# A fused attention and expert kernel: four projections as sums of half-precision halves, waits and queue entries reordered, the choice of rows spread over chunks, the loop over expert pairs unrolled

## The chip, the cores and the metric

The kernel runs on one core of a Trainium2 chip. The metric is the time of one execution on the device in microseconds (us). The core has a matrix engine (PE; PEld is its weight load), a vector engine (DVE), a scalar engine (ACT), GpSimd (POOL) and a queue-issuing engine (SP). DVEq, ACTq, POOLq and SPq stand for transfers that an engine issues. PSUM is the memory that PE writes to, SBUF the working memory.

## The reference

32 sequences of 256 tokens with 256 features pass through a gated cross-attention with 16 heads and then through a mixture of 8 experts, two for each token, at most 1280 tokens for an expert.

```python
x = x + tanh(g_xattn[0]) * xattn(layernorm(x), ctx_1024, ctx_1024, Wq, bq, Wk, bk, Wv, bv, Wo, bo)
x = x + tanh(g_ffn[0]) * ffn(layernorm(x), router_w, wg, wu, wd)

def xattn(query, key, value, ...):
    q, k, v = split(query @ Wq + bq), split(key @ Wk + bk), split(value @ Wv + bv)
    weights = softmax(einsum('bhqd,bhkd->bhqk', q, k) / sqrt(16))
    return merge(weights @ v) @ Wo + bo

def ffn(x, router_w, wg, wu, wd):
    probs = softmax(x @ router_w.T)
    topw, topi = top_k(probs, 2); topw = topw / (topw.sum(-1) + 1e-6)
    # each expert keeps its capacity = 1280 tokens of largest weight
    g, u = disp @ wg, disp @ wu
    eo = (silu(g) * u) @ wd
    # each token adds weight * eo of its experts
```

## The kernel before

**Attention** (`attention`, line 122) is a software pipeline over the 32 sequences. `run` (line 89) calls `step(i, r, turn)` of every engine for i from -1 to 36: ten steps written out, a hardware loop of 7 trips with 3 steps each, and the last steps written out. In one step PE works on several sequences at once: it makes the key projection of sequence i, the row-maximum scores and the value projection of i-1 (`LAG_B`), the scores for the exponentials and the products with the values of i-2 (`LAG_C`), the output projection of i-4 (`LAG_D`), the router logits of i-5 (`LAG_E`), and the query projection of i+1. A step is cut into 8 slots t; at the start of each, PE makes `key_scores(t)` and `scores(t)` (lines 569 and 554); then comes what hangs on t: keys at 1, values at 3, router and output projection at 5 (lines 647 and 656), the transposes of the normalized rows `z` at 6 (line 526), the query projection at 7 (line 671).

The keys and values are already made of halves: a float32 operand is split into a float16 high part (ACT) and a float16 low part (DVE or POOL), and three float16 products (high·high, high·low, low·high) are summed in PSUM. The query and output projections (lines 671 and 656) multiply float32 operands, and PE carries each of these out as two instructions, so 4 products are 8 instructions.

The other engines follow the same slots. ACT takes the exponential of each slot (line 748), copies `zT`, `z2T`, adds biases and normalizes. DVE takes the row maximum of each slot (`mx`, line 918), the moments of the rows, the half splits, and `x1` (line 956), which is the attention's result plus the input. POOL makes `ql`, `kl` (low parts), `an` (line 474, the normalized attention output), `xb`, and small row scales. SP issues nearly all transfers in an order written by hand (lines 326 to 415): among them the stacks of q and k (`qa`, `ka`), which put high and low parts side by side in the partitions, the round trip of the softmax sums through memory (`den`, `rec`, `rinv`, `rb`), the outputs, and the next inputs. Semaphores tie the engines together; every engine works its list in order.

**Start.** All engines wait for twelve input transfers at once (`const_in`); then ACT makes the gate and the high parts, DVE three scaled constants and the low parts, and only then the first rows are normalized. POOL fills rows of `ka` with a constant (line 479, 6 memsets).

**Experts** (`experts`, line 1016). `pair(j)` works two experts; `all_pairs` (line 1142) writes out pair 0, runs pairs 1 and 2 in a hardware loop, and writes out pair 3. An expert has 5 chunks q of 256 rows. For each chunk PE makes `up` four times (m = 0 to 3, 24 products each, line 1334), the transposes of the next chunk's rows (`ps_z`, line 1318, after m = 1), and `down` of the previous chunk (48 products, line 1348, also after m = 1). ACT makes `sg` and `hh`, DVE `hs` and `hl`. POOL gathers rows by an indirect transfer (line 1220) and adds results to the output by another (line 1236): per chunk first `gather` for the chunk after next, then `scatter` of the previous chunk; the scatters wait for each other. DVE weighs the results (`weigh`, `y`, line 1641, at m = 2) and makes the low parts of the next expert's weights (`split_low`, line 1632) at m = 3 of chunks 0, 1 and 2.

Beside the products, the rows of the next expert are chosen in numbered turns, up to four per chunk (`turn_of`): ten rounds of counting (DVE `mask` and `cnt`, PE sums of line 1267), then places, then `slot_rhs` (`hits` and `rhs`, lines 1524 and 1529), four groups `hot` (line 1539) each with 16 small products on PE (`slot_sums`, line 1288), and the row indices (`slot_indices`, line 1543). In a chunk, turn 0 stands in the middle of `down`, turn 1 behind it, turn 2 after `up` of m = 2, turn 3 after `up` of m = 0 of the next chunk.

## Time and profile before

| What | us |
|---|---|
| median of 3 runs | 1441.63 |
| lowest and highest | 1437.59, 1441.93 |
| the profiled execution's own time | 1446.32 |
| its span, first to last instruction | 1444.6 |
| PE busy | 1291.9 (89%) |
| DVE busy | 1020.8 (71%) |
| ACT busy | 709.1 (49%) |
| POOL busy | 479.8 (33%) |

In the profile PE is busy through attention (up to about 640 us), has a gap until about 750 us, in which the last sequences drain and the first expert's rows are chosen, and is busy again to the end. A matmul's duration in the rows overlaps its neighbours, so the time between two starts tells more than the duration of one. The small offset between span and time lies around the first and last instruction.

### The profile page before, as it was taken

What the parts mean: (1) busy time and instruction counts of PE and PEld (TensorE: products, weight loads), DVE (VectorE), ACT (ScalarE), POOL (GpSimd) and SP (SyncE); (2) the same over time, 40 slices, a digit from 0 to 9 for tenths busy, and PEclk for the clock granted to TensorE, in tenths of its full rate; (3) what the DMA queues carried; (4) which work ended last, traced back from release to release, by engine and by line L of the source; (5) the groups of instructions that cost most, each with busy time, mean ns of one, the idle gap of its engine ahead of it and who ended that gap; (6) DMA issues with size and microseconds to landing.
All of it is one profiled execution on the core that took longest, in us unless ns stands there. A gap on an engine that the chain in (4) does not pass through costs nothing.

```text
span 1444.6 us, 34790 instructions
## 1 busy us (share of the span) xinstructions
PE 1291.9 (89%) x12560; PEld 971.4 (67%) x12560; DVE 1020.8 (71%) x1898; ACT 709.1 (49%) x1162; POOL 479.8 (33%) x575
## 2 busy tenths in 40 slices
PE   3899999999999999973179999999989999999995
PEld 2455555556666655542168888888878888888884
DVE  1787877777777777726878787877857788685441
ACT  2477777777777777752033233433323333333331
POOL 5133344444444344322012332333333333332222
PEclk9899999999999999985579999999999999999998
DMA  3245545444454545334123232232322323221112
GB/s 109 75 106 133 137 123 138 140 141 141 140 140 137 139 139 134 105 128 103 62 85 81 34 93 60 60 89 33 94 59 56 89 34 92 58 40 33 31 24 22
DMA packets 156370, 131.33 MB, mean 91 GB/s; under 512 B 32736, under 2 KB 143200, under 8 KB 156256
## 3 DMA queue, kind: packets, MB, share of 16 engines
q1 hardware_dynamic: 139744, 107.67, 26.4%
q0 software_dynamic: 15360, 21.31, 9.0%
q8 instruction: 76, 1.25, 0.4%
q10 hardware_dynamic: 1152, 0.79, 0.2%
q14 instruction: 38, 0.31, 0.1%
HBM read 71.38 MB, written 28.70 MB: 69 GB/s over the span
## 4 chain that ended last, share of the span: by engine, by line
PE 39%; DVE 9%; issue 3%; ACT 1%; DMA 0%; POOL 0%; DVEq 0%; ACTq 0%; POOLq 0%
PE ps_y L1348 12%; PE ps_g L1334 12%; PE ps_u L1334 12%; DVE hl L1648 1%; DVE hs L1668 1%; PE ps_i L1288 1%; DVE mask L1466 1%; ACT sg L1435 1%; DVE hits L1524 1%; DVE hot L1539 1%; PE ps_z L1318 1%; DVE cnt L1471 1%; DVE wl L1591 1%; DVE y L1641 0%; ACT wh L1404 0%
## 5 line engine op out<-in xcount | busy, mean ns | idle before, releaser
L918 DVE TENSOR_REDUCE mx<-ps_s 128x4 f32<-128x1024 f32 x256 | 312.3, 1220 | 113.8 <-PE ps_s L554 113.6
L1435 ACT ACTIVATE sg<-ps_g 128x512 f32<-128x512 f32 x160 | 95.3, 596 | 425.2 <-PE ps_u L1334 425.2
L748 ACT ACTIVATE pT<-ps_k 128x1024 f32<-128x1024 f32 x256 | 260.3, 1017 | 79.2 <-PE ps_k L569 78.8
L1236 POOL DMA_INDIRECT out_rows<-y,sidx x80 | 135.6, 1695 | 428.1 <-issue 157.3
L1668 DVE SCALAR_TENSOR_TENSOR hs<-ps_u,sg 128x512 f32<-128x512 f32 x160 | 110.2, 689 | 157.1 <-ACT sg L1435 156.5
L1348 PE MATMUL ps_y<-wh,hh 128*128 128x256 f16 x640 | 175.3, 274 | 6.5 <-DVE hl L1648 6.5
L1334 PE MATMUL ps_g<-zh,wh 128*128 128x256 f16 x640 | 176.4, 276 | 3.7 <-issue 2.4
L1334 PE MATMUL ps_g<-zh,wl 128*128 128x256 f16 x640 | 176.2, 275 | 2.3 <-issue 2.3
L1334 PE MATMUL ps_u<-zh,wh 128*128 128x256 f16 x640 | 176.2, 275 | 0.0
L1334 PE MATMUL ps_g<-zl,wh 128*128 128x256 f16 x640 | 176.1, 275 | 0.0
L1334 PE MATMUL ps_u<-zl,wh 128*128 128x256 f16 x640 | 176.1, 275 | 0.0
L1334 PE MATMUL ps_u<-zh,wl 128*128 128x256 f16 x640 | 176.1, 275 | 0.0
L1348 PE MATMUL ps_y<-wh,hl 128*128 128x256 f16 x640 | 175.2, 274 | 0.0
L1348 PE MATMUL ps_y<-wl,hh 128*128 128x256 f16 x640 | 175.2, 274 | 0.0
L583 PE MATMUL ps_v<-pT,va 128*32 128x256 f32 x2048 | 139.2, 390 | 1.1 <-ACT pT L748 1.1
L1220 POOL DMA_INDIRECT got<-rows,gidx x80 | 84.7, 1059 | 107.4 <-DVE sidx L1561 58.5
L1424 ACT CAST hh<-hs 128x512 f16<-128x512 f32 x160 | 98.1, 613 | 33.6 <-DVE hs L1668 33.6
L554 PE MATMUL ps_s<-ka,qa 48*128 48x256 f16 x1024 | 99.9, 273 | 15.2 <-DVE mx L918 6.7
L569 PE MATMUL ps_k<-qa,ka 49*128 49x256 f16 x1024 | 101.7, 277 | 12.7 <-ACT pT L748 9.8
L1648 DVE TENSOR_TENSOR hl<-hs,hh 128x512 f16<-128x512 f32 x160 | 109.3, 683 | 1.6
L503 POOL TENSOR_TENSOR ve<-mv,eps_sb 128x2 f32<-128x2 f32 x32 | 6.3, 196 | 274.5 <-DVE mv L975 274.5
L569 PEld LDWEIGHTS ps_k<-qa,ka 49*128 49x128 f16 x1024 | 29.4, 94 | 90.5 <-issue 46.4
(177 smaller groups left out, 2628.9 us busy)
## 6 DMA issues: line engine op xcount, KB each, us to landing
xt<-in_x SPq DMA_DIRECT2D x32, 256.0 KB, 4.1
cT<-in_ctx SPq DMA_DIRECT2D x32, 256.0 KB, 2.9
qa<-qh SPq DMA_DIRECT2D x128, 64.0 KB
ka<-kh SPq DMA_DIRECT2D x128, 64.0 KB, 2.6
xr<-in_x SPq DMA_DIRECT2D x32, 256.0 KB, 2.7
rb<-rinv SPq DMA_DIRECT2D x32, 256.0 KB
out_rows<-x SPq DMA_DIRECT2D x32, 256.0 KB, 2.3
rows<-zr SPq DMA_DIRECT2D x32, 256.0 KB, 2.5
```

Of the source, the lines that this page charges most:

```text
L554: last = nc.tensor.matmul(ps_s[:, a * 512 + c * S:a * 512 + (c + 1) * S], qa[rB][lo:lo + KROWS, t, c * P:(c + 1) * P], ka[rB][lo:lo + KROW ...
L569: last = nc.tensor.matmul(ps_k[:, a * 512 + c * S:a * 512 + (c + 1) * S], ka[rC][lo:lo + KROWS + 1, t, c * P:(c + 1) * P], qa[rC][lo:lo + ...
L583: last = nc.tensor.matmul(ps_v[g // 2][32 * j:32 * j + 32, (g % 2) * S:(g % 2 + 1) * S], va[:, rr, g % 2, c, value_slot(s), :], pT[:, (s / ...
L748: nc.scalar.activation(pT[:, t % NPT, :, :, :].rearrange("p a c q -> p (a c q)"), ps_k[:], ACT.Exp, scale=SM_SCALE / M_SCALE).then_inc(p_d ...
L918: nc.vector.tensor_reduce(mx[:, t // 4, :, :, t % 4].rearrange("p c a -> p a c"), ps_s[:].rearrange("p (a c k) -> p a c k", a=KC, c=TC), A ...
L1236: nc.gpsimd.indirect_dma_start(out=out_rows, out_offset=bass.IndirectOffsetOnAxis(ap=sidx[ep][:, t:t + 1], axis=0), in_=y[par][:, c, :], i ...
L1334: last = nc.tensor.matmul(bank[:, h * CS:(h + 1) * CS], w[:, a:a + P], zz[:, c, :], start=(k == 0), stop=(k == len(terms) - 1))
L1348: last = nc.tensor.matmul(ps_y[par][:, c * D:(c + 1) * D], hx[:, f, c * P:(c + 1) * P], w[:, a:a + D], start=(k == 0), stop=(k == len(term ...
L1424: nc.scalar.copy(hh[par][:, 2 * m:2 * m + 2, :], hs[m % 2][:]).then_inc(hh_done, 1)
L1435: nc.scalar.activation(sg[m % 2][:], ps_g[m % 2][:].rearrange("p (c q) -> p c q", c=2), ACT.Silu, scale=1.0 / (Z_SCALE * W_SCALE)).then_in ...
L1648: nc.vector.tensor_tensor(hl[par][:, 2 * m:2 * m + 2, :], hs[m % 2][:], hh[par][:, 2 * m:2 * m + 2, :], ALU.subtract).then_inc(hl_done, 1)
L1668: nc.vector.scalar_tensor_tensor(out=hs[m % 2][:], in0=ps_u[m % 2][:].rearrange("p (c q) -> p c q", c=2), scalar=H_SCALE / (Z_SCALE * W_SC ...
```

## The change

1. **Attention, numbers.** The query and output projections become sums of halves as well: 12 float16 products instead of 4 float32 ones each. New operands: `wqh`, `wql`, `woh`, `wol` (made once); `zTh` (ACT, in place of `zT`) and `zTl` (DVE, new); `anh` (ACT, new, slot 3) and `anl` (POOL, new, behind `kl`).
2. **Attention, order.** On PE the transposes of `z` stand ahead of the value products of slot 6. On DVE `x1` stands ahead of the row maximum of slot 6, `zTl` behind it. On SP the stack of `kl` stands ahead of the two output transfers.
3. **Start.** Each weight has its own semaphore; the first rows are normalized and transposed before the constants are awaited. The 6 memsets of `ka` move from POOL to DVE, ahead of all else on it.
4. **Experts.** No loop: four pairs written out. `weigh` moves from DVE (m = 2) to ACT (m = 3). `rhs` moves from DVE to POOL, between the gather and the scatter of chunk 2. `slot_sums` and `slot_indices` come one turn later than before, the hot groups stay. `split_low` stands at (chunk, m) = (1, 3), (3, 1), (3, 3).

```diff
-            sp.dma_start(cT[:, 0, :, :], token_rows(ctx_t, 0, S)).then_inc(c_in[0], 16)
-            for dst, src in ((wq_sb, dram["wq"]), (wk_sb, dram["wk"]), (wv_sb, dram["wv"]), (wo_sb, dram["wo"]),
-                             (rt_sb, dram["router"])):
+            weights(0, wq_sb, dram["wq"])
             sp.dma_start(cT[:, 0, :, :], token_rows(ctx_t, 0, S)).then_inc(c_in[0], 16)
+            weights(1, wk_sb, dram["wk"])
...
-                if isinstance(i, int) and i == -1:
-                    for n in range(NBUF):
-                        for a in range(KC):
-                            nc.gpsimd.memset(ka[n][HROWS * a + 32:HROWS * (a + 1), :, :],
...
+                if active(i, LAG_D):
+                    pool.wait_ge(anh_done, i - LAG_D + 1)
+                    nc.gpsimd.tensor_tensor(anl[:], an[:], anh[:], ALU.subtract).then_inc(anl_done, 1)
...
-                        pe.wait_ge(an_done, bD + 1)
+                        pe.wait_ge(anl_done, bD + 1)
                         free(p_out, P_USES, P_O)
                         for c in range(TC):
                             for kc in range(KC):
-                                last = nc.tensor.matmul(ps_p[:, c * D:(c + 1) * D], an[:, kc, c * P:(c + 1) * P],
-                                                        wo_sb[:, kc, :], start=(kc == 0), stop=(kc == KC - 1))
+                                for n, (v, w) in enumerate(terms(anh, anl, woh, wol)):
...
-                        pe.wait_ge(x_out, uses(i, X_USES, X_Z) + 1)
+                        pe.wait_ge(zTh_done, i + 2)
                         free(p_out, P_USES, P_Q)
+                        products = [(w, zTh, c) for c in range(KC) for w in (wqh, wql)] + [(wqh, zTl, c) for c in range(KC)]
...
+                                if v is zTl and m == 0 and c == 0:
+                                    pe.wait_ge(x_out, uses(i, X_USES, X_Z) + 1)
...
+                    if t == 3 and active(i, LAG_D):
+                        act.wait_ge(an_done, i - LAG_D + 1)
...
+                        nc.scalar.copy(anh[:], an[:]).then_inc(anh_done, 1)
...
+            for n in range(NBUF):
+                for a in range(KC):
+                    nc.vector.memset(ka[n][HROWS * a + 32:HROWS * (a + 1), :, :], -M_SCALE).then_inc(mrow_set, 1)
+            dve.wait_ge(mrow_set, KC * NBUF)
...
+LOW_AT = ((1, 3), (3, 1), (3, 3))
...
-            pair(0)
-            with eng.Fori(1, E // 2 - 1) as j:
+            for j in range(E // 2):
                 pair(j)
-            pair(E // 2 - 1)
...
+            def slot_values(e):
+                pool.wait_ge(hits_done, e + 1)
...
+                nc.gpsimd.tensor_tensor(rhs[:], hits[:], tok_v[:].unsqueeze(2).to_broadcast([P, T, HI]),
+                                        ALU.mult).then_inc(rhs_done, 1)
...
+                    if q == 2 and later(e):
+                        slot_values(e + 1)
...
-                elif ROUNDS + 3 <= n < ROUNDS + 3 + OHG:
-                    slot_sums(e, n - ROUNDS - 3)
+                elif ROUNDS + 4 <= n < ROUNDS + 4 + OHG:
+                    slot_sums(e, n - ROUNDS - 4)
...
+            def weigh(nn, par):
+                act.wait_ge(y_mm, nn + 1)
+                act.wait_ge(wsc_done, nn + 1)
...
+                    last = nc.scalar.activation(y[par][:, c, :], ps_y[par][:, c * D:(c + 1) * D], ACT.Copy,
+                                                scale=wsc[nn % 3][:, c, :])
...
+                        if m == 3 and due(nn):
+                            weigh(nn - 1, 1 - par)
...
-                        if m == 2 and due(nn):
-                            weigh(nn - 1, 1 - par)
...
-                        if m == 3 and q < PREP and later(e):
-                            split_low(e + 1, 1 - ep, q)
+                        if (q, m) in LOW_AT and later(e):
+                            split_low(e + 1, 1 - ep, LOW_AT.index((q, m)))
```

How the lists move on three engines (names as in the text above; `REGISTER_ALU` and `ISA` rows are bookkeeping).

DVE in attention, slots 5 to 7 of the third step in the loop body, before:

```order
L964 RECIPROCAL rec<-den 128x32
L913 REGISTER_ALU
L918 TENSOR_REDUCE mx<-ps_s 128x2x2
L951 REGISTER_ALU
L954 REGISTER_ALU
L956 SCALAR_TENSOR_TENSOR x_1<-ps_p,g_tanh,xb 128x512
L913 REGISTER_ALU
L918 TENSOR_REDUCE mx<-ps_s 128x2x2
L968 BN_STATS st<-x_1 128x6 x2
```

and now:

```order
L1020 RECIPROCAL rec<-den 128x32
L967 REGISTER_ALU
L970 REGISTER_ALU
L972 SCALAR_TENSOR_TENSOR x_1<-ps_p,g_sc,xb 128x512
L977 REGISTER_ALU
L982 TENSOR_REDUCE mx<-ps_s 128x2x2
L1025 SCALAR_TENSOR_TENSOR zTl<-ps_x,zTh 128x512
L977 REGISTER_ALU
L982 TENSOR_REDUCE mx<-ps_s 128x2x2
L1036 BN_STATS st<-x_1 128x6 x2
```

`x1` has moved ahead of the maximum of slot 6, and `zTl` is new between the maxima of slots 6 and 7.

SP in attention, from the stack of the high key parts to the next input, before:

```order
L324 DMA ka<-kh 16x8x256 x4
L383 DMA out_rows<-x_0 128x2x256
L386 DMA rows<-zr 128x2x256
L324 DMA ka<-kl 16x8x256 x2
L401 DMA rinv<-rec 128x32
L407 DMA xr<-in_x 128x2x256
L414 DMA rb<-rinv 128x1x512
```

and now:

```order
L343 DMA ka<-kh 16x8x256 x4
L343 DMA ka<-kl 16x8x256 x2
L407 DMA out_rows<-x_0 128x2x256
L410 DMA rows<-zr 128x2x256
L420 DMA rinv<-rec 128x32
L426 DMA xr<-in_x 128x2x256
L433 DMA rb<-rinv 128x1x512
```

The last key stack is issued two transfers earlier; nothing is added or dropped.

POOL in the experts, chunks 1 to 3 of an expert (with what each waits for), before:

```order
L1236 DMA out_rows<-y0,sidx0 8320x256 [waits y_done,added]
L1236 DMA out_rows<-y0,sidx0 8320x256 [waits added]
L1220 DMA got0<-rows,gidx1 128x264 [waits z_mm,wsc_done]
L1220 DMA got0<-rows,gidx1 128x264
L1236 DMA out_rows<-y1,sidx1 8320x256 [waits y_done,added]
L1236 DMA out_rows<-y1,sidx1 8320x256 [waits added]
```

and now:

```order
L1303 DMA out_rows<-y1,sidx1 8320x256 [waits added]
L1287 DMA got1<-rows,gidx1 128x264 [waits z_mm,wsc_done]
L1287 DMA got1<-rows,gidx1 128x264
L1312 TENSOR_TENSOR rhs<-hits,tok_v 128x1280 [waits hot_used,hits_done]
L1303 DMA out_rows<-y0,sidx1 8320x256 [waits y_done,added]
L1303 DMA out_rows<-y0,sidx1 8320x256 [waits added]
L1287 DMA got0<-rows,gidx0 128x264 [waits z_mm,wsc_done,idx_done]
```

`rhs` stands on POOL behind two scatters of the chunk before and two gathers.

## Rows read from the trace of the kernel before

**Rows 1.** Windows of the trace, in the experts: stretch, us, busy time and instructions by engine, clock
```profile
1075.00:1100.00 25.00, 20.25 (x163) 16.87 (x162) 14.41 (x34) 7.27 (x12) 5.53 (x4) 0.86 0.14 24
1350.00:1375.00 25.00, 25.00 (x232) 22.45 (x230) 10.03 (x19) 7.37 (x14) 6.64 (x6) 1.00 0.20 35
```

**Rows 2.** Timeline of PE in attention: start, us, instruction, idle before
```profile
302.71 0.28 PE L632 MATMUL ps_p<-wvh,ch 128*128 128x256 f16 x1
...
304.13 0.39 PE L569 MATMUL ps_k<-qa,ka 49*128 49x256 f16 x4
...
307.44 1.97 PE L656 MATMUL ps_p<-wo_sb,an 128*128 128x256 f32 x8
309.35 0.39 PE L569 MATMUL ps_k<-qa,ka 49*128 49x256 f16 x4
...
312.30 1.99 PE L671 MATMUL ps_p<-zT,wq_sb 128*128 128x256 f32 x8 [0.20 <-ACT zT L738]
```

**Rows 3.** Waits of the SP queue, 300 to 500 us: total, times, longest
```profile
SPq L306 <- DVE qh L925: 10.8, 11, 1.3
```

**Rows 4.** Timeline of ACT: the query bias that opens steps 4, 16, 17 and 31
```profile
86.83 0.84 ACT L729 ACTIVATE q<-ps_p,bq_sb 128x256 f32<-128x256 f32 x2 [1.16 <-PE ps_p L671]
...
314.40 0.84 ACT L729 ACTIVATE q<-ps_p,bq_sb 128x256 f32<-128x256 f32 x2 [1.31 <-PE ps_p L671]
...
332.64 0.84 ACT L729 ACTIVATE q<-ps_p,bq_sb 128x256 f32<-128x256 f32 x2 [1.23 <-PE ps_p L671]
...
589.04 0.84 ACT L729 ACTIVATE q<-ps_p,bq_sb 128x256 f32<-128x256 f32 x2 [1.16 <-PE ps_p L671]
```

**Rows 5.** Timeline of POOL and ACT in one attention step
```profile
318.27 1.28 POOL L474 TENSOR_TENSOR an<-u,rb 128x512 f32<-128x512 f32 x1 [0.42 <-PE ps_p L615]
...
321.83 0.58 ACT L738 COPY z2T<-ps_x 128x512 f32<-128x512 f32 x1
...
329.90 0.59 ACT L738 COPY zT<-ps_x 128x512 f32<-128x512 f32 x1 [0.78 <-PE ps_x L526]
```

**Rows 6.** Timeline of the start: first row moments, first key product
```profile
13.72 0.75 DVE L894 BATCH_NORM_STATS2 st<-xt 128x6 f32<-128x256 f32 x2
...
24.50 0.37 PE L615 MATMUL ps_p<-ch,wkh 128*128 128x256 f16 x1 [1.02 <-ACT q L729]
```

**Rows 7.** Groups of instructions by line: busy us, mean ns of one, idle before
```profile
L479 POOL MEMSET ka<- 32x2048 f16 x6 | 10.8, 1808 | 0.3
L1524 DVE TENSOR_TENSOR hits<-je_x,slot_j 128x1280 f16<-128x1280 f16 x8 | 11.9, 1484 | 0.0
L1614 DVE SCALAR_TENSOR_TENSOR zl<-ps_z,zh 128x512 f16<-128x512 f32 x40 | 27.3, 682 | 0.1
L465 POOL TENSOR_TENSOR ql<-q,qh 128x512 f16<-128x512 f32 x32 | 37.1, 1159 | 79.0 <-DVE qh L925 79.0
L498 POOL TENSOR_TENSOR xb<-xr,bo_g 128x512 f32<-128x512 f32 x11 | 19.0, 1731 | 0.0
```

**Rows 8.** Timeline of PE as attention drains
```profile
637.37 3.76 PE L656 MATMUL ps_p<-wo_sb,an 128*128 128x256 f32 x8
```

**Rows 9.** Waits of PE in the experts, 740 to 1445 us: total, times, longest
```profile
PE ps_i L1288 <- DVE hot L1539: 7.5, 7, 1.2
PE ps_y L1348 <- DVE hl L1648: 6.5, 7, 2.8
PE ps_g L1334 <- issue: 4.8, 2, 2.4
```

**Rows 10.** Timeline of ACT, POOL and PE around chunk 2 of the second expert
```profile
850.36 0.59 ACT L1435 ACTIVATE sg<-ps_g 128x512 f32<-128x512 f32 x1
...
851.46 1.61 POOL L1236 DMA_INDIRECT out_rows<-y,sidx  x1 [6.13 <-DVE y L1641]
...
859.45 1.17 POOL L1220 DMA_INDIRECT got<-rows,gidx  x1 [0.30 <-issue]
...
862.25 0.65 PE L1288 MATMUL ps_i<-rhs,hot 128*64 128x20 f16 x16 [1.04 <-DVE hot L1539]
```

More of the change, by code:

```diff
@@ L155, in attention @@
         g_tanh = sb("g_tanh", [P, 1])
+        g_sc = sb("g_sc", [P, 1])
         descend = sb("descend", [P, E])
@@ L170, in attention @@
         z = sb("z", [P, TC, D])
-        zT = sb("zT", [P, KC, S])
+        zTh = sb("zTh", [P, KC, S], F16)
+        zTl = sb("zTl", [P, KC, S], F16)
         cT = sb("cT", [P, NBUF, KC, S])
@@ L198, in attention @@
         an = sb("an", [P, KC, S])
+        anh = sb("anh", [P, KC, S], F16)
+        anl = sb("anl", [P, KC, S], F16)
         x1 = [sb(f"x1_{n}", [P, TC, D]) for n in range(NBUF)]
@@ L228, in attention @@
         const_in = sem("const_in")
+        w_in = [sem(f"w_in{n}") for n in range(4)]
         const_pool = sem("const_pool")
@@ L377, in step @@
                     stack(ka[r], 1, kh, k_stack)
+                if active(i, 0):
+                    sp.wait_ge(kl_done, i + 1)
+                    alone(sp)
+                    stack(ka[r], 2, kl, k_stack)
                 if active(i, LAG_E):
@@ L964, in step @@
                         nc.vector.reciprocal(rec[:], den[:]).then_inc(rec_done, 1)
+                    if t == 6 and active(i, -1):
+                        dve.wait_ge(zTh_done, i + 2)
+                        if active(i, 0):
+                            dve.wait_ge(p_mm, uses(i - 1, P_USES, P_Q) + 1)
+                        nc.vector.scalar_tensor_tensor(out=zTl[:], in0=ps_x[:].rearrange("p (c q) -> p c q", c=KC),
+                                                       scalar=PA_SCALE, in1=zTh[:], op0=ALU.mult,
+                                                       op1=ALU.subtract).then_inc(x_out, 1)
+                        if not due(i + 1):
+                            low_part(1)
+                            scaled_constants()
+                            low_part(2)
+                            low_part(3)
                     if t == 7 and active(i, LAG_D):
@@ L1075, in experts @@
         zl = [sb(f"zl{n}", [P, KC, CS], F16) for n in range(2)]
-        wsc = [sb(f"wsc{n}", [P, CH, 1]) for n in range(2)]
+        wsc = [sb(f"wsc{n}", [P, CH, 1]) for n in range(3)]
         sg = [sb(f"sg{n}", [P, 2, CS]) for n in range(2)]
@@ L1446, in _ @@
             all_pairs(act, pair)
+            weigh(E * CHUNKS - 1, 1)
         @block.vector
```

153 lines of the change are left out of this document (90 added, 63 removed).

## The prediction

> **What bounds the kernel now.** The slices of the page show two long stretches with PE busy nine tenths or more and a gap between them. So the question in each stretch is what stands between PE's products, and in the gap what chain runs on.
>
> Attention first, in the timeline of PE. A settled step lasts 332.64 - 314.40 = 18.24 us; from the query bias of step 4 to that of step 31 are 27 steps in 589.04 - 86.83 = 502.2 us, 18.6 us each, so some are longer [rows 4]. In the settled part PE stands still only 0.20 us a step, ahead of the query projection [rows 2]. But beside PE runs a second list nearly as full: SP waits for `qh` 10.8 us over 11 steps, 0.98 us a step [rows 3]. If PE's step became shorter by more than that, SP's transfers would set the step.
>
> In the experts PE is full as well: a clean stretch of 25 us holds 232 matmuls [rows 1]. Its holes are three [rows 9]: 7.5 us in 7 waits for `hot`, 6.5 us in 7 waits for `hl`, 4.8 us in 2 waits for nothing that is shown. The last lie where the hardware loop jumps back: that stretch has 163 matmuls instead of 232 and a mean granted clock of 0.86, between the 1.2 and 2.4 GHz levels [rows 1].
>
> **The projections.** The value projection is what the two others become, 12 half-precision products: 304.13 - 302.71 = 1.42 us from its start to the next slot [rows 2]. The output projection now takes 309.35 - 307.44 = 1.91 us, and the query projection, of the same 8 instructions, as much [rows 2]. Each saves 0.49 us. The wait of 0.20 us goes too, if `zTh` is early, as the transposes now stand ahead of the value products. PE alone would give 0.49 + 0.49 + 0.20 = 1.18 us a step.
>
> What is added lies beside this. ACT has `anh` (some 0.5 us) in slot 3: it can start when `z2T` ends, 322.4, and `an` ends at 319.55, 2.9 us earlier [rows 5]. POOL then makes `anl`, about 1.16 us like `ql` [rows 7], to 324.1; PE's output projection starts at 325.8 in this step, so 1.6 us are spare. `zTl` costs DVE 0.68 us like `zl` [rows 7]. `zT` starts at 329.90 [rows 5]; the transposes come 1 us earlier now, so `zTh` ends near 329.7 and `zTl` near 330.4, while PE, at the query projection from about 330.3, has 0.44 us of `zTh` products first. DVE's step grows to about 15.0 us of work, ACT's to 14.7: both under 17. I cost these at nothing; if that cover went, each 0.1 us would cost 2.7 us over 27 steps.
>
> SP is late next. The reordered stack of `kl` moves no work off SP, it only lets the next step's scores start earlier; SP can give back the 0.98 us that it waits, no more. So a step becomes about 17.3 us, and I take 0.98, not 1.18: **27 x 0.98 = 26.5 us**. The bounds: 0.5 us a step if the queue's issues grow longer as steps close up, 1.18 if they shrink.
>
> At the ends of the pipeline: three early steps have the faster query projection alone, one of them at the half clock, 1.2 + 0.5 + 0.5 = **2.2 us**. In the drain the output projection takes 3.76 us at the half clock [rows 8] against an estimated 12 x 0.21 = 2.6; but `anh` and `anl` come into the chain, 1.7 us. Of the four, those with an early `an` gain 1.1 and the others about nothing: **1.5 us** in all.
>
> **The start.** The first row moments start at 13.72, the first key product at 24.50 [rows 6]. The change puts six memsets of 2048 elements on DVE ahead of the moments. No row shows DVE doing one. POOL takes 1.81 us for it; DVE's `hits` take 1484 ns for 1280 elements, 2.37 us for 2048 [rows 7]. Between them I take 2.1 us, 12.6 us in all, so the moments start at 13.4, hardly earlier than now. From there: `z` until 17.5, transposes until 18.7, `zTh` until 19.3, then DVE one after the other `zTl`, `wkl`, the scaled constants (1.4 us now), `wvl`, `wol`, to 23.5, and only then the first key product: **0.9 us** saved (2.6 with POOL's price, nothing with 2.37).
>
> The Trainium skill bears on this: VectorE: DVE Perf Modes, section on zero memsets issued as uint32, says that a memset takes one cycle per element whatever its type, so half precision brings nothing; by its clock of 0.96 GHz that is 2.13 us each, an estimate, and the start would gain 0.9 us as above. If it did not hold, the rival of the fast fill below would be the case.
>
> **The experts.** The loop: 69 matmuls are missing from the stretch with the jump [rows 1], at 25/232 us each **7.4 us**; I take all of it, since pairs 0 and 3 are written out and show no such hole. The `hl` waits: without the last, 6.5 - 2.8 = **3.7 us** in six [rows 9]. They come where DVE has four turns of counting, `weigh` and a low part of weights in one chunk; two of the three leave it.
>
> The `hot` waits become something else. `slot_sums` come one turn later, so `hot` is early, but they also need `rhs`, which is now POOL's, behind two scatters and two gathers. In chunk 2 of the second expert: ACT's `sg` of m = 3 starts at 850.36 [rows 10]; behind it `hh` and then `weigh` with 0.84 us, as the two activations in [rows 4], so `y` is ready at 852.2, where the scatter starts 0.9 us later, at 853.1 instead of 851.46 [rows 10]. All behind it shifts by 1.7 us: the second gather ends at 862.3 instead of 860.6 (859.45 + 1.17) [rows 10]. `rhs` has 1280 elements; at the rate of `ql`, 1159 ns for 512 [rows 7], that is 2.9 us, to 865.3. PE was free at 861.2 (862.25 less the wait of 1.04) [rows 10], now makes `up` first, 2.6 us, and is there at 863.85. It waits 1.45 us instead of 1.04: 7 x 0.41 = **2.9 us lost**. The bounds: at the rate of `xb`, 1731 ns for 512, `rhs` takes 4.3 us and the loss is 13 us; with no wait the gain is 7.5.
>
> The skill has a rule against this: GPSIMD Engine Reference, section on key points, says that GpSimd shares its interfaces to SBUF with VectorE and meets contention with its two-input instructions. DVE runs several (`hl`, `hot`) in that time. If so, `rhs` takes what `xb` takes, and the sum below would end 10 us higher; the row of `xb`, slower than `ql` at equal size, agrees so far.
>
> Two small losses: in the first selection `rhs` on POOL takes 1.4 us longer but only the third `hot` group waits for it, **0.4 us**; ahead of the last `down`, `weigh` delays `hh` on ACT by 0.84 less an idle 0.25, **0.6 us**.
>
> **The sum.** 26.5 + 2.2 + 1.5 + 0.9 + 7.4 + 3.7 - 2.9 - 0.4 - 0.6 = 38.3 us. Against the profiled execution's 1446.3 us that is 1408.0. The median of the runs is 4.7 us below that execution, so I predict 1403 us for the median.
>
> **Rivals.**
>
> *The queue lengthens.* The mean step of 18.6 us against 18.24 settled says that some steps are longer by a us or more, though their work is the same [rows 4]. If closing up brings SP's issues there everywhere, a step gains 0.5 us: 13 us less gain, **1416 us**. Chance 0.18.
>
> *The fast fill.* If DVE fills at under 0.7 us, the memsets end before the first rows land, near 5 us, and the first key product waits for the constants, which land at 11.2 as now, plus DVE's 3.1 us: near 14.5 instead of 23.6, 9 us more: **1394 us**. For it: half-precision output; against it: the DVE rows above. Chance 0.12.
>
> *POOL is in time.* If the gathers and `rhs` are done before 863.85, the `hot` waits go without a successor: 2.9 + 7.5 = 10.4 us more, **1392 us**. Chance 0.13.
>
> *Slower.* The chain `an`, `anh`, `anl` and output projection replaces a single wait, and behind it DVE now holds the maximum of slot 6 until `x1` can run. It decides once `an` ends after 322.4: ACT then stands at `anh` with the next exponential behind it, and so PE. For each us that `an` is later beyond 2.9 us, a step grows by one us. At 4.7 us later, 28 steps lose 1.8 us each, 50 us against the 38 gained: **1453 us**. For it: `rb`, which `an` needs, is at the end of SP's list, and SP is to run full. Against it: the spare of 2.9 us holds in all settled steps. Chance 0.05.
>
> **Numbers.** Forecast 0.52, queue 0.18, fast fill 0.12, POOL in time 0.13, slower 0.05. The range 1386 to 1421 takes in the middle of the first four and their bounds in part; it leaves out the slower case and two bad ends falling together, under 0.2. No change that can be told is within 0.3% (4.3 us). Faster by more: 0.94; within it: 0.02; slower: 0.04.
>
> **What would show it.** Attention: query biases 17.3 us apart, SP's wait for `qh` gone, 12 products behind each projection's start, no wait of PE for `zTl` or `anl`. If steps are 17.1 and SP still waits, the queue was no bound. Start: six memsets on DVE of about 2.1 us, the first key product near 23.6. Experts: no stretch of 25 us with under 200 matmuls, no `hl` waits but the last, waits at `slot_sums` of about 1.4 us released by POOL's `rhs`. Wrong altogether: waits of ACT for `an` in slot 3, or new waits of PE without a releaser in the written-out pairs.

## The result, and the profile after

The changed kernel takes **1458.4 us** (median of 4 runs, 1456.21 to 1461.41) beside 1441.78 of the kernel before: a ratio of 1.0122, 95% interval 1.0095 to 1.015. It is slower by 1.2%; forecast were 1403 us and a range of 1386 to 1421. The profiled execution took 1461.41 us, span 1459.6, which is 15.0 us over the span before.

Where the 15.0 us lie is read from one activation that opens each step and one that opens each chunk. Timeline of ACT in the kernel before (its `q` rows are [rows 4]; `zh` is made once a chunk, 40 times):

```profile
23.52 0.84 ACT L729 ACTIVATE q<-ps_p,bq_sb 128x256 f32<-128x256 f32 x2 [3.87 <-PE ps_p L671]
...
726.12 0.60 ACT L1412 ACTIVATE zh<-ps_z 128x512 f16<-128x512 f32 x1 [37.28 <-PE ps_z L1318]
...
1395.91 0.60 ACT L1412 ACTIVATE zh<-ps_z 128x512 f16<-128x512 f32 x1
```

and after:

```profile
23.24 0.84 ACT L753 ACTIVATE q<-ps_p,bq_sb 128x256 f32<-128x256 f32 x2 [1.32 <-PE ps_p L694]
...
83.00 0.84 ACT L753 ACTIVATE q<-ps_p,bq_sb 128x256 f32<-128x256 f32 x2 [0.61 <-PE ps_p L694]
...
235.37 0.84 ACT L753 ACTIVATE q<-ps_p,bq_sb 128x256 f32<-128x256 f32 x2 [0.69 <-PE ps_p L694]
...
576.81 0.84 ACT L753 ACTIVATE q<-ps_p,bq_sb 128x256 f32<-128x256 f32 x2 [0.61 <-PE ps_p L694]
...
714.99 0.60 ACT L1502 ACTIVATE zh<-ps_z 128x512 f16<-128x512 f32 x1 [37.76 <-PE ps_z L1397]
...
851.77 0.60 ACT L1502 ACTIVATE zh<-ps_z 128x512 f16<-128x512 f32 x1
...
877.50 0.60 ACT L1502 ACTIVATE zh<-ps_z 128x512 f16<-128x512 f32 x1
...
1410.32 0.60 ACT L1502 ACTIVATE zh<-ps_z 128x512 f16<-128x512 f32 x1
```

| stretch | forecast, us | measured, us |
|---|---|---|
| to the first `q` | -0.9 | -0.3 |
| steps 0 to 4 | -2.2 | -3.6 |
| 27 steps, 4 to 31 | -26.5 | -8.4 (502.2 to 493.8) |
| `q` of step 31 to the first `zh` (drain, first selection) | -1.1 | +1.1 (137.1 to 138.2) |
| first to last `zh` | -8.2 | +25.5 (669.8 to 695.3) |
| last `zh` to the end | +0.6 | +0.6 |

So attention gave a third of what it should, and the experts lost what they should have won, and more. Waits of PE in the experts, 740 us to the end (total, times, longest), answering to [rows 9]:

```profile
PE ps_i L1367 <- POOL rhs L1312: 30.0, 7, 5.2
PE ps_y L1427 <- DVE hl L1727: 3.2, 1, 3.2
```

The `hl` waits but the last, the `hot` waits and the wait without a releaser have gone, as forecast. In their place PE waits for `rhs`: 5.2 us and not 1.4 in three of the seven chunks, 3.6 to 3.8 in the next three and 3.0 in the last, 30.0 us in all where 7 x 1.45 = 10.2 was forecast. The chunk above, from 851.77 to 877.50, takes 25.7 us. Timeline of PE in it (start, us, instruction, idle before):

```profile
864.25 1.03 PE L1367 MATMUL ps_i<-rhs,hot 128*64 128x20 f16 x16 [5.23 <-POOL rhs L1312]
865.22 0.40 PE L1413 MATMUL ps_g<-zh,wh 128*128 128x256 f16 x1
...
870.31 0.31 PE L1413 MATMUL ps_g<-zh,wh 128*128 128x256 f16 x1
870.45 0.27 PE L1413 MATMUL ps_g<-zl,wh 128*128 128x256 f16 x1
```

The 24 products of `up` behind the wait take 870.31 - 865.22 = 5.1 us, where 24 x 0.109 = 2.6 is usual. The windows show why (busy time and instructions of PE, PEld, DVE, ACT, POOL, then the granted clock):

```profile
859.00:864.30 5.30, 0.07 (x2) 0.05 (x2) 1.29 (x2) 2.91 (x3) 4.65 (x3) 0.93 0.42 76
864.30:870.30 6.00, 6.00 (x40) 4.49 (x41) 1.37 (x2) 0.00 (x0) 0.00 (x0) 0.50 0.01 3
870.30:876.00 5.70, 5.70 (x64) 4.96 (x62) 3.81 (x5) 2.95 (x6) 1.77 (x1) 0.99 0.08 6
```

PE stood for 5.2 us, and then worked at the lower of its two levels, 1.2 GHz, for 6 us. The wait costs its 5.2 us and 3 more. In the kernel before, the wait of 1.04 us [rows 10] was followed by products at full pace:

```profile
862.83 0.28 PE L1334 MATMUL ps_g<-zh,wh 128*128 128x256 f16 x1
862.95 0.27 PE L1334 MATMUL ps_g<-zl,wh 128*128 128x256 f16 x1
```

Why is `rhs` late? Timeline of POOL in the same chunk; the numbers in brackets are POOL's own idle time:

```profile
848.33 2.83 POOL L1303 DMA_INDIRECT out_rows<-y,sidx  x1 [6.88 <-ACT y L1493]
856.36 2.57 POOL L1303 DMA_INDIRECT out_rows<-y,sidx  x1 [5.20 <-DMA out_rows<-y,sidx]
859.23 1.01 POOL L1287 DMA_INDIRECT got<-rows,gidx  x1 [0.30 <-issue]
860.54 1.28 POOL L1287 DMA_INDIRECT got<-rows,gidx  x1 [0.30 <-issue]
861.84 2.36 POOL L1312 TENSOR_TENSOR rhs<-hits,tok_v 128x1280 f16<-128x1280 f16 x1
```

Rows of three timelines of the kernel before, beside [rows 10]: DVE's `wl`, the next load of SP, and the second scatter of POOL:

```profile
852.19 2.28 DVE L1632 SCALAR_TENSOR_TENSOR wl<-raw,wh 128x2048 f16<-128x2048 f32 x1
...
854.63 0.38 SPq L1012 DMA_DIRECT2D raw<-in_L_ffn_wu  x1
...
856.12 1.58 POOL L1236 DMA_INDIRECT out_rows<-y,sidx  x1 [3.05 <-PE ps_z L1318]
```

To lay the changed rows beside [rows 10], add 4.83 us (DVE's `hits` start at 851.93 here, 856.76 before). The first scatter then starts at 853.16; forecast was 853.1. PE is there at 864.25 - 5.23 + 4.83 = 863.85; forecast was 863.85. Everything wrong lies between: the scatter's issue takes 2.83 us where it took 1.61, it lands 5.20 us later where 3.05 had passed, and the second takes 2.57 where 1.58. That is 4.4 us together. Rows of two other engines stand there. DVE:

```profile
847.39 2.28 DVE L1721 SCALAR_TENSOR_TENSOR wl<-raw,wh 128x2048 f16<-128x2048 f32 x1
...
856.27 1.22 DVE L1628 TENSOR_TENSOR hot<-slot_p,pe_x 128x1024 f16<-128x1024 f16 x1
```

and the SP queue:

```profile
849.76 0.37 SPq L1081 DMA_DIRECT2D raw<-in_L_ffn_wg  x1
```

Both slow scatters start inside a DVE instruction, and the first one's data move while the 1 MB of the next expert's weights load.

The other chunks take these causes apart. Where PE waits 3.6 to 3.8 us, the second scatter starts no later than DVE's `hot` and takes 1.57 us. In the last of the seven there is no load any more: its first scatter starts inside `wl` as well and takes 2.83 us, but lands 3.17 us later.

### The profile page after: what moved, and what is told of

Same layout as the page of the kernel before. It is cut to its first block, busy times and chain, and to the rows that moved or that the text cites. A ratio compares the mean times of both kernels' runs of the same rounds, so it can differ in the third digit from the quotient of the medians.

```text
span 1459.6 us, 34857 instructions
## 1 busy us (share of the span) xinstructions
PE 1271.2 (87%) x12816; PEld 951.6 (65%) x12816; DVE 1027.7 (70%) x1851; ACT 756.6 (52%) x1276; POOL 548.1 (38%) x609
## 4 chain that ended last, share of the span: by engine, by line
PE 39%; DMA 4%; POOL 3%; issue 2%; ACT 2%; DVE 1%; POOLq 0%; DVEq 0%
PE ps_g L1413 13%; PE ps_u L1413 12%; PE ps_y L1427 12%; DMA out_rows<-y,sidx 4%; PE ps_i L1367 1%; POOL rhs L1312 1%; POOL got L1287 1%; PE ps_z L1397 1%; ACT wh L1483 1%; POOL out_rows L1303 1%; ACT hh L1514 1%; ACT y L1493 0%; ACT sg L1525 0%; DVE mask L1559 0%; DVE cnt L1564 0%
## 5 line engine op out<-in xcount | busy, mean ns | idle before, releaser
L1303 POOL DMA_INDIRECT out_rows<-y,sidx x80 | 151.7, 1896 | 403.4 <-ACT y L1493 220.7
L1413 PE MATMUL ps_g<-zh,wl 128*128 128x256 f16 x640 | 179.2, 280 | 0.0
L1413 PE MATMUL ps_g<-zl,wh 128*128 128x256 f16 x640 | 179.2, 280 | 0.0
L1287 POOL DMA_INDIRECT got<-rows,gidx x80 | 89.7, 1122 | 91.6 <-DVE sidx L1650 39.8
L1727 DVE TENSOR_TENSOR hl<-hs,hh 128x512 f16<-128x512 f32 x160 | 117.9, 737 | 7.6 <-ACT hh L1514 7.0
L597 PEld LDWEIGHTS ps_v<-pT,va 128*32 128x32 f32 x2048 | 53.9, 110 | 51.3 <-issue 23.3
```

Source lines behind the costliest of these rows:

```text
L597: last = nc.tensor.matmul(ps_v[g // 2][32 * j:32 * j + 32, (g % 2) * S:(g % 2 + 1) * S], va[:, rr, g % 2, c, value_slot(s), :], pT[:, (s / ...
L1287: nc.gpsimd.indirect_dma_start(out=got[par][:, c, :], out_offset=None, in_=rows, in_offset=bass.IndirectOffsetOnAxis(ap=gidx[ep][:, t:t + ...
L1303: nc.gpsimd.indirect_dma_start(out=out_rows, out_offset=bass.IndirectOffsetOnAxis(ap=sidx[ep][:, t:t + 1], axis=0), in_=y[par][:, c, :], i ...
L1413: last = nc.tensor.matmul(bank[:, h * CS:(h + 1) * CS], w[:, a:a + P], zz[:, c, :], start=(k == 0), stop=(k == len(terms) - 1))
L1727: nc.vector.tensor_tensor(hl[par][:, 2 * m:2 * m + 2, :], hs[m % 2][:], hh[par][:, 2 * m:2 * m + 2, :], ALU.subtract).then_inc(hl_done, 1)
```

## The experiments

Fifteen kernels ran, in four groups (e1 to e4; e5, e6, e7, e9; e8, e10 to e12; e13 to e15), each with the kernel before on the same chip. "Steps 12 to 31" is the time between these two query biases, "experts" that from the first `zh` to the last, both of the profiled execution.

| run | edit | us | ratio to before [95%] | steps 12 to 31 | experts |
|---|---|---|---|---|---|
| (before) | | 1441.8 | | 347.8 | 669.8 |
| (after) | | 1458.4 | 1.0122 [1.0095, 1.015] | 341.4 | 695.3 |
| e1 | `rhs` on DVE | 1412.1 | 0.9817 [0.9769, 0.9865] | 342.6 | 647.3 |
| e2 | `weigh` on DVE | 1414.0 | 0.9828 [0.9783, 0.9874] | 340.0 | 650.9 |
| e3 | low part later | 1457.6 | 1.0128 [1.0077, 1.018] | 342.3 | 689.4 |
| e4 | `rhs` before gathers | 1426.8 | 0.9926 [0.9899, 0.9952] | 345.2 | 658.2 |
| e5 | `x1` order back | 1462.6 | 1.0164 [1.012, 1.0208] | 344.3 | 694.6 |
| e6 | `kl` order back | 1457.8 | 1.0123 [1.0065, 1.0182] | 337.9 | 693.4 |
| e7 | 4 products less | 1457.1 | 1.0136 [1.0093, 1.0179] | 346.6 | |
| e9 | fills on POOL | 1454.5 | one run | 342.1 | 695.8 |
| e8 | before, unrolled | 1428.3 | 0.9918 [0.9892, 0.9945] | 347.2 | 659.6 |
| e10 | e1, `xr` from ACT | 1439.1 | 0.9987 [0.9969, 1.0005] | 360.2 | 647.5 |
| e11 | e1 + e6 + e9 | 1405.7 | 0.9766 [0.9742, 0.9791] | 336.5 | 647.2 |
| e12 | e1, one transfer more | 1415.1 | 0.9823 [0.9797, 0.9849] | 347.2 | 647.7 |
| e13 | e1 + e9, sums early | 1402.8 | 0.9756 [0.9731, 0.9782] | 335.3 | 648.3 |
| e14 | e1 + e9, only `rinv` early | 1414.4 | 0.9836 [0.9802, 0.9871] | 349.5 | 647.8 |
| e15 | e11, 4 products less | 1409.7 | 0.9792 [0.976, 0.9823] | 338.9 | |

### The experts: is it `rhs`, and why is it late?

**e1: `rhs` back on DVE.**

```diff
-                    if q == 2 and later(e):
-                        slot_values(e + 1)
...
+                nc.vector.tensor_tensor(rhs[:], hits[:], tok_v[:].unsqueeze(2).to_broadcast([P, T, HI]),
+                                        ALU.mult).then_inc(rhs_done, 1)
```

> Theory: the seven long chunks of the changed kernel (25.8 down to 22.4 us between two `zh`, 169.8 in all) come from PE's wait for POOL's `rhs` (5.2 us) and the stretch at the half clock behind it. With `rhs` back on DVE, ahead of the `hot` groups, it is ready some 4 us before PE asks; the seven fall to about 17 us each, so 1458 - 51 = 1407 to 1410 us, and no wait of PE at `slot_sums`. Rival one: DVE, 1.5 us fuller in that chunk, is late with `hot` as before: 1 us each, 1417. Rival two: the waits are only where another delay shows (ACT's `weigh`, later scatters): then they move elsewhere and the time stays above 1440.

Measured 1412.1 us. All seven chunks take 17.58 us, and of the waits of PE in the experts one is left:

```profile
PE ps_y L1416 <- DVE hl L1720: 3.2, 1, 3.2
```

In the changed kernel the seven chunks took 169.8 us; 169.8 - 7 x 17.58 = 46.7, and the medians of the two runs differ by 46.3. One instruction of 2.4 us, where it stands in the changed kernel, costs 46 us. Both rivals fall.

**e2: `weigh` back on DVE at m = 2, `rhs` stays on POOL.**

```diff
-                        if m == 3 and due(nn):
-                            weigh(nn - 1, 1 - par)
...
+                        if m == 2 and due(nn):
+                            weigh(nn - 1, 1 - par)
```

> `rhs` stays on POOL; `y` is made by DVE at m = 2 again. Theory: `rhs` is late because `y` comes 1.7 us later than before and the first scatter then meets the 1 MB load of weights that is issued at 849.8 (landing 5.2 instead of 3.05 us, issue 2.83 instead of 1.6). With `y` at 845.7 the scatter starts at 846.6, both scatters are done at 853.3, the gathers at 856.2, `rhs` at 858.6, before PE asks at 859.0: no waits, 1407 to 1412 us. Rival: POOL's queue is late by its own length whatever `y` does: waits of 3 us or more stay, 1440 to 1455.

Measured 1414.0 us, with a single wait for `rhs` left, of 1.7 us; its chunk takes 21.04 us where the other six take 17.64 to 17.67. So POOL could carry `rhs`: what made it late was `y`, 1.7 us later on ACT, which brought the scatter under the two obstacles. Either of the two moves alone cost little or nothing (the experts take 647.3 and 650.9 us); together they cost 46 us.

**e3: the first low part of the weights, and so the load behind it, later.**

```diff
-LOW_AT = ((1, 3), (3, 1), (3, 3))
+LOW_AT = ((2, 1), (3, 1), (3, 3))
```

> `weigh` and `rhs` stay as in the changed kernel; only the first low part of the weights goes from (chunk 1, m = 3) to (chunk 2, m = 1), so the 1 MB load behind it is issued some 8 us later, after both scatters. Theory (the load meets the scatter): the first scatter lands in 3.05 us again, `rhs` ends near 860.1 and PE waits 1.1 us instead of 5.2, too short to cost clock: 7 x 7 us less, 1409 to 1418 us. Rival (the scatter is slow for another reason, such as DVE working beside POOL): the waits stay at 5 us, 1455 to 1460.

Measured 1457.6 us, and so it looks like the rival. The rows say otherwise. POOL in the same chunk:

```profile
846.31 1.78 POOL L1303 DMA_INDIRECT out_rows<-y,sidx  x1 [7.19 <-ACT y L1493]
851.16 2.50 POOL L1303 DMA_INDIRECT out_rows<-y,sidx  x1 [3.06 <-DMA out_rows<-y,sidx]
853.96 3.07 POOL L1287 DMA_INDIRECT got<-rows,gidx  x1 [0.30 <-issue]
857.34 0.97 POOL L1287 DMA_INDIRECT got<-rows,gidx  x1 [0.30 <-issue]
858.33 2.34 POOL L1312 TENSOR_TENSOR rhs<-hits,tok_v 128x1280 f16<-128x1280 f16 x1
```

With the load out of the way the first scatter lands in 3.06 us again and its issue takes 1.78: that half of the theory holds. But DVE's `wl` now runs from 853.86 to 856.15, and the gather that starts at 853.96 takes 3.07 us instead of 0.97. The obstacle moved from one POOL instruction to the next. PE's waits became 3.7 us in all seven chunks (26.1 us, from 30.0), and the lower clock still follows them (a mean of 0.67 in the 5.2 us behind that of this chunk; chunks of 22.9 to 24.6 us). My expectation had only the load in it.

**e4: `rhs` ahead of the gathers.**

```diff
+                    if q == 2 and later(e):
+                        slot_values(e + 1)
                     if q < CHUNKS - 2:
                         gather(nn + 2, k % 2, e, ep, q + 2)
...
-                    if q == 2 and later(e):
-                        slot_values(e + 1)
```

> POOL makes `rhs` ahead of the two gathers instead of behind them. Theory: it starts when the second scatter is issued, 2.9 us earlier, so PE's wait falls from 5.2 to about 2.4 us. If the half clock follows a wait of 2.4 as it does one of 5.2, the gain is 7 x 2.9, 1438; if not, 7 x 5.5, 1420. Rival (the gathers are what is urgent, and a later gather makes `z` late): new waits of PE for the transposes of 2 us each and no gain, 1455.

Measured 1426.8 us, between the two answers; the seven waits become six, two of 2.3 us and four of 1.1 to 1.2, and no new ones appear. This run also prices the clock. A wait of 1.1 to 1.2 us makes its chunk 1.2 to 1.3 us longer than 17.58; the one of 1.73 in e2 makes it 3.4 longer; the two of 2.33 make it 2.4 and 4.1 longer; in e3, 3.7 us make it 5.4 to 7.0 longer; in the changed kernel 5.2 us make it 8.1 to 8.2 longer. The same wait does not always cost the same: behind one of the two of 2.33 us the mean granted clock is 0.70 for 5.6 us, behind the other it stays 1.00.

**e8: the kernel before with its pairs written out.**

```diff
-            pair(0)
-            with eng.Fori(1, E // 2 - 1) as j:
+            for j in range(E // 2):
                 pair(j)
-            pair(E // 2 - 1)
```

> The kernel before, with its four pairs of experts written out and nothing else changed. Theory: the hole at the loop's jump (one interval between two `zh` of 24.13 us instead of 16.26) goes, 7.9 us, to 1432 to 1434 us beside 1441. Rival: the code's own fetching costs as much elsewhere in written-out pairs, and the time stays within 2 us.

Measured 1428.3 beside 1440.8, 12.5 us faster; the experts' stretch is 10.2 us shorter, of which the chunk with the jump has 7.9 (24.13 to 16.25). The term of 7.4 us holds. The rest of the gain is spread over other chunks and the drain, and its cause stays open.

### Attention: what holds the step at 18.0 us?

Five more profiles of the changed attention (e1 to e4, e9) put steps 12 to 31 at 340.0 to 345.2 us, 18.0 a step; before it was 18.3. Waits of the SP queue, 300 to 500 us. Before there was a second line beside that of [rows 3]:

```profile
SPq L306 <- DMA rinv<-rec: 6.1, 11, 0.6
```

and after:

```profile
SPq L318 <- DMA rinv<-rec: 9.0, 11, 0.9
SPq L318 <- DMA rsum<-u: 7.0, 9, 1.3
```

and of POOL:

```profile
POOL an L493 <- DMA rb<-rinv: 21.4, 11, 2.6
```

The wait for `qh` has gone, as forecast. But SP still stands 16.0 us in 11 steps, 1.45 each: now for its own small transfers to land.

**e5: `x1` behind the maximum of slot 6 again** (on DVE the block of `x1` back to where it was).

```diff
-                    if t == 6 and active(i, LAG_D):
-                        dve.wait_ge(p_mm, uses(i, P_USES, P_O) + 1)
...
                         nc.vector.tensor_reduce(mx[:, t // 4, :, :, t % 4].rearrange("p c a -> p a c"),
...
+                    if t == 6 and active(i, LAG_D):
+                        dve.wait_ge(p_mm, uses(i, P_USES, P_O) + 1)
```

> The changed kernel with `x1` behind the maximum of slot 6 on DVE again, as before. Attention is read by the query biases of steps 12 to 31 (341 to 345 us in five runs of the changed attention, 348 before). Theory one, DVE's standstill: in the changed order DVE stands 1.0 us a step for the output projection with the maximum behind it, and PE waits 0.16 us for `mx`; undone, steps fall to 17.5 us, 333. Theory two, the long way round: `x1`, moments, `sh`, `zr`, exponential, PE's next products are a ring, of which ACT's wait for `sh` (0.5 us a step) and PE's wait for `pT` (0.46) are the end; `x1` 1.2 us later makes steps 0.3 to 0.8 us longer, 347 to 358. If both orders give 341 to 345, neither matters.

344.3 us: inside the spread of the changed order. Neither theory holds; this order is worth nothing that shows.

**e6: SP's stack of `kl` behind the outputs again.**

```diff
-                if active(i, 0):
-                    sp.wait_ge(kl_done, i + 1)
...
                     sp.dma_start(token_rows(rows, b, D), zr[rr][:]).then_inc(rows_out, 16)
+                if active(i, 0):
+                    sp.wait_ge(kl_done, i + 1)
```

> The changed kernel with SP's stack of `kl` behind the outputs again, as before. Theory: with steps of 18.0 us the stack of `kl` would come too late for PE's next scores, as it did already in the early steps of the kernel before (3.3 us in 3 waits); new waits of 0.3 to 1 us a step, steps 12 to 31 in 347 to 360 us. Rival: SP has room now (it no longer waits for `qh`), and the order is worth nothing: 341 to 345.

337.9 us, below all six profiles of the changed order, so neither answer holds; e11 and e15, with the same order, have 336.5 and 338.9. (4 us of 1458 are too little for the medians of so few runs, and they don't show them.) PE does wait for the stack again (7.2 us in 11), but SP's wait for `rinv` falls from 0.82 to 0.52 us a step and POOL's for `rb` from 1.9 to 1.0. In the old order the stack of `kl` stands between the two stores of 256 KB and the write of `rinv`, and `rinv` lands 1.7 us after its issue (median); without it there, 1.9.

**e7: 4 of 12 products of the value projection left out.**

```diff
-                                for n, (v, w) in enumerate(terms(ch[rB], cl[rB], wvh, wvl)):
+                                for n, (v, w) in enumerate(((ch[rB], wvh), (cl[rB], wvh))):
```

> The changed kernel without the 4 products of `wvl` in the value projection (of 12), so a part of the value projection is left out: 4 x 0.109 = 0.44 us of PE a step that lies outside the chain of `x1`. Theory one, PE's own work sets the step and its waits only add to it: steps 12 to 31 fall by 19 x 0.44 = 8.3 us, to 333 to 337. Theory two, the step is set by a chain over the other engines or by SP's list, and PE's waits are what is left over: PE's waits grow by 0.4 us a step and the time of steps 12 to 31 stays at 341 to 345. In between, both.

346.6 us. PE has 5.4 us less to do in 200 (186.6 busy instead of 192.0) and the step is no shorter. e15 leaves out the same 4 products on e11.

> The version with `kl` behind the outputs (steps 12 to 31 in 337 us), without the 4 products of `wvl` in the value projection, a part of the computation. If PE's own work holds the step there: 8 us less, 328 to 331. If not: 336 to 340, and PE's wait for the stack of `kl` (0.6 us a step) grows.

338.9 instead of 336.5. PE's wait for the stack of `kl` grew a little, from 0.6 to 0.7 us a step, and for `mx` to 0.3. So in neither order does less work on PE alone shorten the step.

**e9: the fills of `ka` on POOL again** (DVE's six memsets out, the six of the kernel before in).

```diff
-                    nc.vector.memset(ka[n][HROWS * a + 32:HROWS * (a + 1), :, :], -M_SCALE).then_inc(mrow_set, 1)
...
+                            nc.gpsimd.memset(ka[n][HROWS * a + 32:HROWS * (a + 1), :, :],
```

> The changed kernel with the six fills of `ka` on POOL again. Theory: they take DVE 2.25 us each (1.76 and 0.48 between two), so the first moments wait until 14.33; on POOL they end near 14.2 and the row scales come right behind: first query bias at 22.0 instead of 23.24, a gain of 1.2 us at the start and none anywhere else. Rival: the first bias stays at 23.2, since weights and not the rows come last.

The first query bias comes at 21.68 us, 1.6 earlier than with the fills on DVE, and at 21.66 in e11 and e13 to e15, which have the same edit.

**e10: e1 with the load of `xr` issued by ACT in slot 7.**

```diff
-                    sp.dma_start(xr[:], token_rows(x, b, D)).then_inc(xr_in, 16)
...
+                        nc.scalar.dma_start(xr[:], token_rows(x, b, D)).then_inc(xr_in, 16)
```

> The changed kernel with `rhs` on DVE (the first run), and one transfer less on SP a step: the load of `xr` is issued by ACT in slot 7. Theory one, SP's list of 22 transfers and its waits set the attention step (it stands 1.45 us a step, waiting for `rec` and for the sums' transfer, the rest is issuing): about 0.6 us less a step, steps 12 to 31 in 329 to 334 us, and 1412 - 17 = 1395 to 1400 us in all. Theory two, the ring over DVE, POOL and ACT (moments, `sh`, `zr`) sets it: 341 to 345 as now, SP's waits grow by 0.6 us a step, 1409 to 1414 us. ACT's own time for the issue may take 0.1 to 0.3 us of the gain.

Measured 1439.1 us and 360.2: a step is 0.9 us longer with one transfer less on SP. Waits of SP and POOL there, 300 to 500 us:

```profile
SPq L318 <- DMA rinv<-rec: 28.7, 11, 3.0
SPq L318 <- DMA rsum<-u: 3.8, 5, 1.2
POOL an L487 <- DMA rb<-rinv: 37.0, 11, 3.9
```

On SP, `xr` had stood between the write of `rinv` and the load of `rb` that needs it, and filled the time to landing. Issued by ACT, its 256 KB start some 1 us ahead of `rinv`, which then lands 3.0 us after its issue instead of 1.9 (medians). The delay reaches PE: it waits 5.6 us in 7 for `anl`, which hangs on `rb` by way of `an` and `anh` (none in e1). The list became shorter and the wait in it longer. What ACT's own 0.42 us for the issue adds is not separated from this.

**e12: e1 with one small transfer more.**

```diff
+                    sp.dma_start(extra[:], dram["bq"]).then_inc(extra_in, 16)
```

> As the first run, with one small transfer more on SP a step (1 KB, behind the load of `xr`, for nothing). Theory one (SP's list sets the step): 0.5 to 0.7 us more a step, steps 12 to 31 in 351 to 356 us, 1427 to 1432 us in all. Theory two (the ring over the engines): SP's waits of 1.45 us a step take it up, 341 to 345 us, 1409 to 1414 in all. If both hang together, between the two.

347.2 us: 0.24 a step more than e1, for some 0.5 us of issue (`xr` at 345.08, `extra` at 345.59). SP's wait for `rinv` fell from 8.9 to 3.4 us in 11 steps, and that for `rsum` rose from 8.7 to 11.0. This fits the third of the three answers but does not show it: 347.2 is only 2.0 us above the highest of the six profiles of the unchanged list.

**e11, e13, e14: the orders of SP.** e11 has the order of e6. e13 moves the write of `rinv` and the load of `rb`; e14 moves only the write, to behind the stack of `kl`. The edit of e13:

```diff
                     stack(ka[r], 1, kh, k_stack)
...
+                    sp.dma_start(rinv.rearrange("(p n) -> p n", p=P), rec[:]).then_inc(rec_out, 16)
...
                     stack(ka[r], 2, kl, k_stack)
...
+                    sp.dma_start(rb[:, rr, :, :], rinv.rearrange("(j n) -> j n", j=8).unsqueeze(1)
...
                     sp.dma_start(token_rows(out, b, D), x1[rr][:]).then_inc(x1_out, 16)
```

> The changed kernel with `rhs` on DVE, SP's stack of `kl` behind the outputs as before, and the fills of `ka` on POOL. If the three add up: 1412 us of the first run, less 4 (steps 12 to 31 took 338 us with `kl` back, not 342) and less 1.5 (first query bias at 21.7), so 1405 to 1408 us. If the order of `kl` made no difference and 338 was chance: 1410.

> `rhs` on DVE and the fills on POOL as in the run before; on SP the write of `rinv` comes directly behind the stack of `kh` (where `rec` is 1.5 us old) and the load of `rb` behind that of `kl`, both ahead of the two stores of 256 KB. Theory (the chain of the softmax sums through SP, `rec`, `rinv`, `rb`, `an`, and SP's wait of 0.8 us for `rinv` in it, holds the step at 18.0): `rb` lands 3 us earlier, POOL's wait for it (1.8 us a step) and SP's for `rinv` go, steps 17.2 to 17.5 us, steps 12 to 31 in 327 to 333 us, 1395 to 1401 us in all. Rival (another ring holds it, the order of SP's transfers only moves the waits): 337 to 345, 1405 to 1411 us.

> As the run before this, but only the write of `rinv` goes ahead of the two stores of 256 KB; `rb` stays last. If `rinv` lands late because it is issued behind these stores: SP's wait for it (0.8 us a step) goes, but `rb` is issued at most 0.8 us earlier; steps 12 to 31 near 336 us, as with `kl` between them. If `rb`'s own place counts more, it stays above 340.

e11: 1405.7, the three add up. e13: 1402.8 us, the lowest median of all, steps 12 to 31 in 335.3; the intervals of e11 and e13 overlap, so these two are not told apart. POOL's wait for `rb` is gone and SP's for `rinv` too; what SP waits for now:

```profile
SPq L318 <- DMA rsum<-u: 7.0, 9, 1.2
SPq L318 <- DVE qh L992: 5.0, 10, 0.7
```

e14: 349.5, the slowest of the orders with all transfers on SP, with waits of 18.9 us for `rsum` and of POOL for `rb` 28.2 in 11. The write of `rinv` alone brings nothing: that is the second of its two answers, by which `rb`'s own place counts. The same 24 transfers (22 in the expectation of e10 is a miscount) in four orders give 335 to 349 us: SP's order is part of what holds the step. e13 fell short of its 327 to 333, though: with that chain out of the way the step still is 17.65 us. What holds it there, with PE busy 17.0 us of it and SP issuing 16.6, each waiting for the other a little, stays open.

## Why the prediction was wrong, point by point

- **The step "all behind it shifts by 1.7 us".** This one cost most. The first scatter's start and PE's arrival came within 0.1 us of the forecast. Between them I carried the shift through as a constant, with the durations of [rows 10], although both scatters moved to other neighbours. The wait was 5.23 us instead of 1.45. The rows needed were in the trace of before: there `wl` runs from 852.19 to 854.47 and SP's load is issued at 854.63. A scatter at 851.46 starts ahead of both; one at 853.1, with its 1.61 us, starts inside `wl` and is still being issued when the load is.
- **The cost of a wait.** I summed waits at their length. 5.23 us cost 8.2, and the seven, 30.0 us long, 46.7. The term for `hot` was +2.9 with bounds of -7.5 and +13. The waits that they replaced were 7.5, so the term is +39. The bound was too narrow because the duration of `rhs` was its only unknown. That duration was not what failed: 2.36 us against 2.9.
- **The term 27 x 0.98 = 26.5.** Measured 8.4 in this pair, and 0.28 us a settled step over the two profiles of the old attention and the six of the new (18.29 to 18.01). PE's work fell as worked out: a projection takes 1.41 us to the next slot instead of 1.91, and the wait for `zT` has gone. The output projection after:

```profile
337.10 0.27 PE L673 MATMUL ps_p<-woh,anh 128*128 128x256 f16 x1
...
338.51 0.39 PE L583 MATMUL ps_k<-qa,ka 49*128 49x256 f16 x4
```

  But I took SP's wait for `qh` as room that could be given back and left the rest of its list alone. A list in order with round trips in it also waits for its own landings, and those waits took the place of the one that went: `qh` 0.98 and `rinv` 0.55 us a step before (the latter 6.1 us in 11), `rinv` 0.82 and `rsum` 0.64 after. The reordering of `kl`, which I costed at nothing, lost some 4 us by e6. My rival of the lengthening queue named SP, but its mechanism did not occur: the step less SP's waits is 16.8 us before and 16.5 after. Its gain of 0.5 us a step was still too much. That these waits of SP hold the step is likely from e6, e10 and e13, and not shown: with the wait for `rinv` gone in e13 the step is still 17.65.
- **Start.** A fill takes DVE 1.76 us, not 2.1, but the next starts 2.25 us after it, so all six end at 14.3. The first key product came at 24.22, not at 23.6. Here are the rows:

```profile
10.28 1.76 DVE L955 MEMSET ka<- 32x2048 f16 x1 [0.48 <-issue]
12.53 1.76 DVE L955 MEMSET ka<- 32x2048 f16 x1 [0.48 <-issue]
14.33 0.75 DVE L943 BATCH_NORM_STATS2 st<-xt 128x6 f32<-128x256 f32 x2
```

  The Trainium skill, VectorE: DVE Perf Modes, section on zero memsets issued as uint32, says that a memset takes one cycle per element; by its clock of 0.96 GHz that is 2.13 us, an estimate. The row, 1.76 us, is shorter and the distance of two rows, 2.25, longer than that; the distance is what the moments waited for, and it is 6% above the estimate.
- **Drain and first selection.** Forecast -1.1, measured +1.1 in this pair; from `q` of step 31 to the first `zh` it is 137.1 and 134.3 us in the two profiles of the old attention, 134.3 to 141.9 in six of the new. The gain of 1.5 did not show.
- **Early steps.** -3.6 against -2.2, but the bias of step 4 lies anywhere between 83.0 and 86.9 us in the six profiles of this attention, so the term is not tested.
- **As forecast:** the loop (7.4; 7.9 in its chunk by e8), the `hl` waits but the last, 0.6 us in the last chunk. [Rows 9] left out a fourth hole, 3.36 us for `cnt` at 740.90; it stands at 729.74 after, as long as before, and so touches no term. The slower rival, ACT waiting for `an`, did not happen in settled steps; the time came out on its side by another road.
- **"POOL in time"** is, for the experts, what e2 is but for one wait: 18.9 us less than before there. e1, with `rhs` on DVE, has 22.5 less. Of both, 10.2 come by the unrolling alone (e8).

## What to carry to other kernels

When an instruction moves to a queue, or a step on it starts later, do not shift the rest by a constant: lay the new times over the other engines' rows and see which instruction each now starts inside, and which transfer its data meet. Price a wait of PE by what follows it, too: here those of 1.1 to 1.2 us cost about themselves, that of 1.73 twice its length, those of 5.2 three more. An in-order list with round trips need not gain from fewer entries, as e10 lost with one fewer: keep something useful between the issue of a transfer and the entry that waits for it, and put large stores behind small transfers that others wait for, as e13 does.
